# A causal attention and routed feed-forward kernel: the second softmax pass runs 64 beats behind the first instead of 96, and the routed stage's hand-overs move

### What does this kernel compute?

```python
def _L0_attn_ref(x, ...):                     # B, S, H = 8, 1024, 256; 16 heads of 16
    xn = layernorm(x) * ln_g + ln_b
    q, k, v = split(xn @ w_qkv.T + b_qkv)
    scores = where(causal, q @ k.T * scale, -inf)
    probs = softmax(scores / 0.1) * clip(sigmoid(xn @ w_ent.T + b_ent), 0.1, 2.0)
    return ((probs @ v) @ w_out.T + b_out) * 0.1
def _L0_ffn_ref(x, ...):
    light_out = light_local_attn(x, ...)      # windows of 128, 8 heads of 64
    scores_q, idx_q = route(x, q_routing_token, 256)
    scores_kv, idx_kv = route(x, kv_routing_token, 512)
    routed_out = heavy_attn(x[idx_q], x[idx_kv], ...) * scores_q
    return light_out + zeros_like(x).at[idx_q].set(routed_out)
x = layernorm(x + _L0_attn_ref(x, ...))
x = layernorm(x + _L0_ffn_ref(x, ...))
```

### Which lines change?

In the causal stage the first pass now runs 64 beats ahead: in beats 0 to 31 of a unit TensorE makes the last 32 score tiles of that same unit, in beats 32 to 95 the first 64 of the next. The maxima of a unit's second half are closed in beats 32 to 36 (before: 0 to 4), and their transpose is in beat 37 (before: 7); those of the next unit's first half are closed in beats 81 to 85 (before: 49 to 53), and their transpose is in beat 87 (before: 63 or 58). The second pass still needs them at beats 48 and 0. The V products are no longer split over two beats, and six of the eight now stand in beats that have the values products. In the routed stage the first load of chosen rows no longer waits for the end of the local stage and is issued ahead of another load; the scaling of the next rows moves from steps 6 and 7 to 5 and 6. At the end, the sums of the last but one sequence are made ahead of the copy of the last output tile; for the last two sequences each gathered tile has a semaphore of its own; the last sequence's rows are stored tile by tile, its norm is taken in halves, and its output is stored in quarters.

```diff
+        SHIFT = 32
-        M1_SLOT = 7
+        M1_SLOT = 37
-        V_SLOT = (36, 41, 47, 52, 65, 71, 76, 81)
-        GATE_SLOT, VX0_SLOT, VX1_SLOT = 55, 64, 10
-        OT_SLOT = {0: {45: 3, 61: 0, 87: 1, 90: 2}, 1: {32: 3, 55: 0, 61: 1, 85: 2}}
-        M0_SLOT = {0: 63, 1: 58}
-        M0_CHAIN = BEATS // 2 + 1
+        V_SLOT = (30, 41, 46, 54, 62, 70, 78, 82)
+        GATE_SLOT, VX0_SLOT, VX1_SLOT = 57, 61, 10
+        OT_SLOT = {0: {45: 3, 61: 0, 89: 1, 92: 2}, 1: {33: 3, 58: 0, 65: 1, 74: 2}}
+        M0_SLOT = {0: 87, 1: 87}
+        M0_CHAIN, M1_CHAIN = BEATS // 2 + 1 + SHIFT, SHIFT
-        TWO_PART = ("v", "pj", "y")
+        TWO_PART = ("pj", "y")
+        def score_at(u, n):
+            return (u, n + BEATS - SHIFT) if n < SHIFT else (u + 1, n - SHIFT)
...
-                        tok = P * (2 * t + part)
-                        for kt in range(KT):
-                            last = pe.matmul(psM[:, C * part:C * part + C], xnT[:, kt, tok:tok + P], wv[:, kt, g, 0:C],
-                                             start=kt == 0, stop=kt == KT - 1)
+                        for q in range(2):
+                            tok = P * (2 * t + q)
+                            for kt in range(KT):
+                                last = pe.matmul(psM[:, C * q:C * q + C], xnT[:, kt, tok:tok + P], wv[:, kt, g, 0:C],
+                                                 start=kt == 0, stop=kt == KT - 1)
...
-                    if f["ahead"]:
-                        i, idx = divmod(n, NCH)
+                    us, ns = score_at(u, n)
+                    scored = f["ahead" if n >= SHIFT else "main"]
+                    if scored:
+                        i, idx = divmod(ns, NCH)
...
+            load_chosen(0)
             sp.wait_ge(l_done, 1)
             load_x(1)
-            load_chosen(0)
...
-            store_rows(B - 1)
-            for b in (B - 2, B - 1):
-                for half in range(2):
-                    store(b, half)
+            for s in range(ST):
+                need(sp, *gone(B - 1, f"W{s}"))
+                sp.dma_start(routed_rows[B - 1][P * s:P * s + P, :], rr[:, s, :]).then_inc(rr_out, 16)
+            for half in range(2):
+                store(B - 2, half)
+            for quarter in range(4):
+                t0 = NT // 4 * quarter
+                need(sp, o_ok, NT * (B - 1) + t0 + NT // 4)
+                sp.dma_start(out[B - 1].rearrange("(t p) n -> p t n", p=P)[:, t0:t0 + NT // 4, :],
+                             y[:, (B - 1) % 2, t0:t0 + NT // 4, :]).then_inc(o_out[(B - 1) % 2], 16)
...
-                                            bounds_check=NQ, oob_is_err=False).then_inc(g_ok[b % 2], 16)
+                                            bounds_check=NQ, oob_is_err=False).then_inc(g_tile[c] if b >= B - 2 else g_ok[b % 2], 16)
...
-            rstds(B - 1)
+            rstds(B - 1, slice(0, NT // 2))
+            rstds(B - 1, slice(NT // 2, NT), B)
...
-                    if n >= 6 and b + 2 < B:
-                        spread(b + 2, range(3 * (n - 6), 3 * (n - 6) + 3))
+                    if n in (5, 6) and b + 2 < B:
+                        spread(b + 2, range(3 * (n - 5), 3 * (n - 5) + 3))
...
-                    if n == STEPS - 2 and b + 2 < B:
+                    if n == STEPS - 3 and b + 2 < B:
                         slot_scores(b + 2)
-            take(B - 1, "W1")
             for k in range(NT):
                 summed(B - 2, k)
+            take(B - 1, "W1")
             for k in range(NT):
                 normed(B - 2, k)
             for k in range(NT):
                 summed(B - 1, k)
-            for k in range(NT):
+                if k >= NT - 2:
+                    normed(B - 1, 2 * (k - NT + 2))
+                    normed(B - 1, 2 * (k - NT + 2) + 1)
+            for k in range(NT // 2, NT):
                 normed(B - 1, k)
```

More of the change, by code:

```diff
@@ L648, in step @@
                 for n in range(BEATS):
-                    if f["ahead"]:
-                        i, idx = divmod(n, NCH)
+                    if f["ahead" if n >= SHIFT else "main"]:
+                        us, ns = score_at(u, n)
+                        i, idx = divmod(ns, NCH)
                         j, c, a, w = S_ITEMS[idx]
-                        need(v, sc, BEATS * (u + 1) + n + 1)
+                        need(v, sc, BEATS * us + ns + 1)
                         if a + w == P * (j + 1):
-                            v.tensor_tensor_reduce(out=psS[:, n % 3, 0:w], in0=psS[:, n % 3, 0:w], in1=mask_qk[:, 512 - w:512], scale=1.0,
+                            v.tensor_tensor_reduce(out=psS[:, ns % 3, 0:w], in0=psS[:, ns % 3, 0:w], in1=mask_qk[:, 512 - w:512], scale=1.0,
                                                    scalar=-3e38, op0=ALU.add, op1=ALU.max, accum_out=m2[:, i, j, c:c + 1]).then_inc(mx, 1)
                         else:
-                            v.tensor_reduce(m2[:, i, j, c:c + 1], psS[:, n % 3, 0:w], AX.X, ALU.max).then_inc(mx, 1)
+                            v.tensor_reduce(m2[:, i, j, c:c + 1], psS[:, ns % 3, 0:w], AX.X, ALU.max).then_inc(mx, 1)
                     if n - 1 in OT_SLOT[hg] and f["tail" if OT_SLOT[hg][n - 1] == 3 else "main"]:
@@ L661, in step @@
                         chunk_out(OT_SLOT[hg][n - 2])
-                    if f["main"] and n <= 4:
-                        maxima(u, 1, n)
+                    if f["main"] and 0 <= n - M1_CHAIN <= 4:
+                        maxima(u, 1, n - M1_CHAIN)
                     if f["main"] and n == M1_SLOT + 1:
@@ L859, in step @@
                     m, h = divmod(n, 4)
-                    if f["ahead"] and n % (BEATS // 2) == 0:
-                        need(pe, stk[1 - hg][2 * n // BEATS], 192 * ((b + 1) if hg == 0 else (b + 2)))
+                    us, ns = score_at(u, n)
+                    scored = f["ahead" if n >= SHIFT else "main"]
+                    if scored and ns % (BEATS // 2) == 0:
+                        need(pe, stk[us % 2][2 * ns // BEATS], 192 * (us // 2 + 1))
                     if f["main"] and n % (BEATS // 2) == 0:
@@ L864, in step @@
                         need(pe, k_ones, 2)
-                    if f["ahead"]:
-                        i, idx = divmod(n, NCH)
+                    if scored:
+                        i, idx = divmod(ns, NCH)
                         j, c, a, w = S_ITEMS[idx]
-                        g1 = 1 - hg
-                        need(pe, mx, BEATS * (u + 1) + n + 1 - 3)
-                        pe.matmul(psS[:, n % 3, 0:w], qs[g1][0:QK_ROWS, i, P * j:P * j + P],
+                        g1 = us % 2
+                        need(pe, mx, BEATS * us + ns + 1 - 3)
+                        pe.matmul(psS[:, ns % 3, 0:w], qs[g1][0:QK_ROWS, i, P * j:P * j + P],
                                   ks[g1][0:QK_ROWS, i, a:a + w], start=True, stop=True).then_inc(sc, 1)
@@ L1230, in feed_forward @@
         g_ok = [sem(f"h_g_ok{g}") for g in range(2)]
+        g_tile = [sem(f"h_g_tile{c}") for c in range(NT)]
         y_ok = sem("h_y_ok")
@@ L1350, in routed_loads @@
                         store(b - 2, half)
-            store_rows(B - 1)
-            for b in (B - 2, B - 1):
-                for half in range(2):
-                    store(b, half)
-            sp.wait_ge(rr_out, 16 * B)
-            for g in range(2):
-                sp.wait_ge(o_out[g], 32 * (B // 2))
+            for s in range(ST):
[8 more added lines that the diff above has]
+                             y[:, (B - 1) % 2, t0:t0 + NT // 4, :]).then_inc(o_out[(B - 1) % 2], 16)
+            sp.wait_ge(rr_out, 16 * (B + 1))
+            sp.wait_ge(o_out[B % 2], 32 * (B // 2))
+            sp.wait_ge(o_out[(B - 1) % 2], 32 * (B // 2) + 32)
         block = ctx.enter_context(nc.Block())
@@ L1385, in fetch @@
                 need(pool, z_in, 16 * B)
-                pool.wait_ge(rr_out, 16 * (b + 1))
+                pool.wait_ge(rr_out, 16 * (b + 1 if b < B - 1 else B + 1))
                 need(pool, o_out[b % 2], 32 * (b // 2))
@@ L1391, in fetch, with rstds @@
                                             in_offset=bass.IndirectOffsetOnAxis(ap=backT[:, at:at + 1], axis=0),
-                                            bounds_check=NQ, oob_is_err=False).then_inc(g_ok[b % 2], 16)
[L1394 to L1398, removed]
+                                            bounds_check=NQ, oob_is_err=False).then_inc(g_tile[c] if b >= B - 2 else g_ok[b % 2], 16)
+            def rstds(b, ts=slice(0, NT), e=None):
+                e = b if e is None else e
+                pool.wait_ge(ag_ok, NT * b + ts.stop)
+                pool.tensor_tensor(rstd[:, b % 2, ts], mv[:, b % 2, ts, 1], eps[:, ts], ALU.add).then_inc(rch, 1)
+                pool.wait_ge(rch, e + 1)
+                pool.tensor_tensor(rstd[:, b % 2, ts], rstd[:, b % 2, ts], mhalf[:, ts], ALU.pow).then_inc(r_ok, 1)
             def norms(u):
@@ L1840, in summed @@
             def summed(b, k):
-                v.wait_ge(g_ok[b % 2], 128 * (b // 2 + 1))
```

(6 more changed lines are left out.)

### Where does the old version spend its time?

How to read it: one execution, slowest core, us unless ns; L and a number is a source line. 1 busy time by engine, 2 the same in 40 slices (tenths; PEclk the granted TensorE clock), 3 DMA queues, 4 the chain that set the end, 5 groups by cost and what they waited for, 6 DMA issues and landing times. The chain is left out here.

```text
span 2598.2 us, 42692 instructions
## 1 busy us (share of the span) xinstructions
PE 2338.1 (90%) x14763; PEld 1284.6 (49%) x14763; DVE 1818.2 (70%) x5284; ACT 1464.9 (56%) x3272; POOL 637.5 (25%) x557
## 2 busy tenths in 40 slices
PE   3899999999999999999985999999999969999992
PEld 1444444444444444445433666666666644554451
DVE  3978788787888878887814676767677744576674
ACT  1166666666766666666672656565664225555551
POOL 3101121211212112220212222222221253545413
PEclk8799999999999999999997999999999989999996
DMA  6534535436344264453204000000000022234313
GB/s 129 91 60 66 107 67 84 81 61 108 73 77 88 54 107 79 67 79 57 49 22 122 17 9 17 10 16 13 14 16 2 1 67 73 71 83 112 74 41 85
DMA packets 138518, 159.17 MB, mean 61 GB/s; under 512 B 23171, under 2 KB 108590, under 8 KB 138209
## 3 DMA queue, kind: packets, MB, share of 16 engines
q1 hardware_dynamic: 128512, 140.09, 27.1%
q0 software_dynamic: 9216, 14.78, 3.0%
q10 hardware_dynamic: 576, 1.57, 0.2%
HBM read 105.18 MB, written 61.74 MB: 64 GB/s over the span
## 5 line engine op out<-in xcount | busy, mean ns | idle before, releaser
L564 ACT ACTIVATE pf<-psT 128x512 f32<-128x512 f32 (+3 forms) x1536 | 670.8, 495 | 369.8 <-PE psT L883 266.4
L654 DVE CUSTOM_DVE_ANT_0 psS<-psS,mask_qk 128x128 f32<-128x128 f32 (+3 forms) x1024 | 496.4, 499 | 205.7 <-PE psS L871 204.3
L871 PE MATMUL psS<-ks,qs 96*128 96x512 bf16 (+3 forms) x1536 | 506.0, 334 | 52.5 <-DMA ks<-part_scratch 23.0
L880 PE MATMUL psT<-qs,ks 99*128 99x512 bf16 (+3 forms) x1536 | 491.6, 329 | 21.9 <-ACT pf L564 18.4
L657 DVE TENSOR_REDUCE m<-psS 128x1 f32<-128x512 f32 x512 | 350.5, 685 | 55.1 <-PE psS L871 53.1
L871 PEld LDWEIGHTS psS<-ks,qs 96*128 96x128 bf16 x1536 | 151.0, 98 | 286.5 <-DVE m L654 82.0
L854 PE MATMUL psO<-pf,vx 128*32 128x512 f32 (+3 forms) x3072 | 288.8, 494 | 0.0
L1412 POOL TENSOR_TENSOR l_pn<-l_pr,l_rs 128x1024 f32<-128x1024 f32 x64 | 121.3, 1896 | 549.2 <-DVE l_rs L1640 549.2
L883 PE MATMUL psT<-mask_kq,ident_b 128*128 128x128 bf16 x1024 | 223.6, 220 | 0.0
L880 PEld LDWEIGHTS psT<-qs,ks 99*128 99x128 bf16 x1536 | 150.3, 98 | 142.4 <-ACT pf L564 97.2
L1380 POOL DMA_INDIRECT chosen_scratch<-h_xb,rowT x128 | 127.8, 998 | 122.3 <-DVE h_xb L1816 78.0
(11 more groups left out here) (281 smaller groups left out, 4070.4 us busy)
## 6 DMA issues: line engine op xcount, KB each, us to landing
qs<-part_scratch SPq DMA_DIRECT2D x192, 128.0 KB, 6.1
ks<-part_scratch SPq DMA_DIRECT2D x192, 128.0 KB, 6.6
part_scratch<-qp SPq DMA_DIRECT2D x32, 384.0 KB, 2.6
part_scratch<-kp SPq DMA_DIRECT2D x32, 384.0 KB, 3.3
xin<-in_L_attn_x_dram SPq DMA_DIRECT2D x8, 1024.0 KB, 11.9
xres<-in_L_attn_x_dram SPq DMA_DIRECT2D x8, 1024.0 KB, 15.0
x_scratch<-xn SPq DMA_DIRECT2D x32, 256.0 KB, 2.1
l_xu<-x_scratch SPq DMA_DIRECT2D x16, 512.0 KB, 3.9
```

Source lines behind the costliest of these rows:

```text
L564: act.activation(pf[:, m % RING, h, 0:w], psT[:, n % 3, 0:w], ACT.Exp, scale=SCALE).then_inc(ex, 1)
L654: v.tensor_tensor_reduce(out=psS[:, n % 3, 0:w], in0=psS[:, n % 3, 0:w], in1=mask_qk[:, 512 - w:512], scale=1.0, scalar=-3e38, op0=ALU.add ...
L871: pe.matmul(psS[:, n % 3, 0:w], qs[g1][0:QK_ROWS, i, P * j:P * j + P], ks[g1][0:QK_ROWS, i, a:a + w], start=True, stop=True).then_inc(sc, 1)
L880: last = pe.matmul(psT[:, n % 3, 0:w], ks[hg][:, i, P * j:P * j + P], qs[hg][:, i, a:a + w], start=True, stop=not diag)
```

### How fast was the old version?

| what | value |
| --- | --- |
| time, median of 3 | 2598.19 us (2597.02 to 2601.07) |
| the profiled execution's own time, and its span | 2599.88 us, 2598.2 us |
| TensorE (PE) busy | 2338.1 us, 90% |
| VectorE (DVE) busy | 1818.2 us, 70% |
| ScalarE (ACT) busy | 1464.9 us, 56% |
| GpSimd (POOL) busy | 637.5 us, 25% |

### Did it help?

Run time stayed within half a per cent, down by 0.38%.

| what | before | after |
| --- | --- | --- |
| time, median of 14 | 2598.89 us | 2588.69 us |
| ratio, 95% interval | | 0.9962, 0.9955 to 0.9969 |
| span of the profiled execution | 2598.2 us | 2587.1 us |

The change is faster by 10 us, where 38 were forecast. The windows of the kernel after, for the stretches of the earlier trace rows: the columns are the same.

The account below looks back on a forecast made before the run. The prediction took VectorE to bound the first causal beats and TensorE the middle. Savings of 17 + 12 + 15 = 44 us, less 6 us for late maxima, gave 2560 us, between 2541 and 2584.

Parts of the forecast that it names:

- the causal part of the change: Causal stage: 17 us less from the shorter lag, 6 us taken off for late maxima, nothing for the V regrouping.
- the sign: Whole kernel: faster 0.89, within 0.2% 0.03, slower 0.08.
- The overlap at the start and the end: Causal stage: a lag of 64 beats turns 32 beats of each single pass into 32 common ones, 17 us less.
- The failing step: Middle of the causal stage: 1440 common beats stay bound by TensorE, whose work is the same; no change in time.
- the regrouped V products: Causal stage: the V regrouping was given nothing.
- Late maxima: Causal hand-over: 6 us taken off for some units; strongest way to slower, 5 us stall in 16 units, 2634 us.
- The routed stage: Rounds 12 us less and end 15 us less; the earlier load of chosen rows gives nothing.
- Its end: End of the routed stage: gather about 8 us earlier, a semaphore for each tile 7 us less; 15 us counted.
- Its rounds: Routed rounds: earlier scaling removes the 2.30 us late transposes in six rounds, up to 14 us, 12 counted.
- the start, given nothing: Routed start: the earlier load of chosen rows gives nothing; the next sequence's load and scatter still hold it.

### Why was the prediction wrong?

The main cause: the causal part of the change, forecast to save 11 us (17 less 6), costs 24 us. With the routed part alone the kernel took 2564.8 us; with the whole change it takes 2588.7 us. The forecast was 2560 us, the sign was right, and the size was not.

- **The overlap at the start and the end** was forecast at 17 us: a lag of 64 beats instead of 96 turns 32 beats of each pass alone into 32 common beats. The mechanism is there: the first pass alone and the second alone together took 37.6 us less. By the prices that the score tiles and exponentials of the kernel before give (0.69 and 0.59 us for a beat of either pass alone, 0.82 for a common one) the trade was worth 15 us rather than 17. Its gain went in the common beats.
- **The failing step** is that the middle of the causal stage "stays bound by TensorE, whose work is the same", so that the new slots and the regrouped V products were given nothing. The 1472 common beats took 34 us longer than at the rate of before. TensorE's products were much the same; its waits were not. In 980 us of the middle its idle time rose from 58.1 to 82.1 us, and the same stretch held 2.5% fewer products. Beside the score tiles and the products with the values, TensorE's work there passes through one PSUM bank, and each use must be emptied by VectorE or ScalarE before the next. TensorE's waits at that bank rose from 8.0 to 29.7 us for the output transposes and from 11.5 to 20.5 us for the maxima's, while those for score tiles fell by only 4.3 us.
- **What each part costs.** Moving the slots alone, with the lag of 96 and V split over two beats as before: 15.3 us (2564.8 to 2580.2). Whole V products: 9.7 us at the old lag (2589.9 against 2580.2) and 17.5 us at the new one (2588.7 against 2571.2). At the new lag an odd unit, which makes V, took 81.4 us with V whole and 79.1 with V split. In the trace TensorE then makes no score tile for 1.8 us (1.3 with V split), the other two engines run dry, and V is emptied late. The shorter lag: 9.0 us won with V split, and 1.2 us, within the noise, with V whole.
- **Late maxima** were taken off with 6 us, as stalls on their two transfers. Those were harmless: a transfer landed in 1.4 us (median; 6.2 before), and TensorE waited for one once, 1.5 us. The wait moved ahead of them: the transpose stands one or two beats behind the five VectorE operations that close the maxima (three or more before). But that wait alone isn't the loss: with the operations made earlier it fell from 20.5 to 5.8 us and the kernel took 2588.2 us, 0.5 us less, since 11.3 us of it came back at the score tiles.
- **The clock** took a share. From 1180 to 1300 us the granted clock averaged 0.97 (1.00 before). Between the first exponential and the last the trace has five stretches at half clock from 200 us on, where the kernel before has one. Four stand behind waits at the bank, in beats 91 to 95 of even units, and one behind a wait of 2.39 us of TensorE for VectorE at the score tiles. The last eight beats of an even unit took 7.7 us without such a stretch and 9.2 us with it (6.4 before). Whole even units with one took on average 1.7 us longer than those without, so the three in the middle cost some 5 us by that estimate.
- **The routed stage** was forecast at 27 us (12 for the rounds, 15 for the end) and saved 34 to 35. Its end came as forecast: 15.7 us. Its rounds and their start saved 19.4 instead of 12: the 2.30 us gap ahead of a round is gone in all six rounds (13.8), and the start, given nothing, gave about 2; the other 3 to 4 us were not followed up. So the 10 us that the change gained come from this stage alone, and its surplus of 7 to 8 us hid a part of the loss.

Open: how the 15.3 us of the slots divide among the slots of V and its gate, of the output transposes and of the odd units' maxima, which no run moved alone. By units they lie as follows: at lag 96 with V split an odd unit of the middle took 79.4 to 79.7 us (one 82.1) where it took 78.2 before, and an even one, in which only two output transposes moved, by two beats each, took 82.4 or 82.6 us without a stretch at half clock, as before (82.5), and 83.7 to 84.2 with one. Whether the beats with the products with the values are a good place for whole V products is open too: the run that moved V out of them took 2606.2 us, but it also moved V closer to other uses of the bank.

### What carries over to other kernels?

Where many small jobs share one buffer, read the idle time ahead of each writer of that buffer, not the busy share of the engine: the distance in time between two uses is a resource like any other, and moving slots can trade one wait for the next. Work that goes into one long stretch of the leading engine can starve those that feed on it when the stretch is longer than their buffers hold (here three tiles and 1.8 us). An engine at 94% busy isn't a bound that stays where it is: its 6% of idle time can grow. Before a wait is taken away, ask which engine's total work it comes from: a wait on an engine that is just as late afterwards comes back elsewhere.

### What did the runs show of the hardware?

Behind waits at one bank of 0.5 to 1.3 us each the granted clock fell in some units and not in others: TensorE was busy for 4.0 of 6 us in the window ahead, and the next short stretch was granted 0.50; two units later, behind the same waits and 4.1 of 6 us busy, it was granted 1.00. The Trainium skill, "TensorE: Matmul & The Clock Gate", Part 1, says that the clock is set by how busy the engine has been; that the falls stand behind waits agrees, and why the same waits brought none elsewhere no run here shows. The runs of the kernel after spread further than those before, 2585.7 to 2596.5 us against 2597.0 to 2602.2; whether the clock is the reason was not tested. The transfers of the maxima, 24 KB each, landed in 6.2 us (median) in the slots of before and in 1.4 us in the new ones.
